# A cross-layer recommender tower: one exact pair of layer 1 becomes a split pair held in PSUM

### Which function is being tuned?

```python
e = stack([tbl_f[ids[:, f]] for f in range(32)], axis=1)      # (512, 32, 64)

def _cin_layer(h, x0, W, b):
    z = einsum('bhd,bmd->bhmd', h, x0).reshape(bsz, H * M, d)
    out = einsum('bcd,oc->bod', z, W) + b[None, :, None]
    return relu(out)

out0 = _cin_layer(e, e, W0, b0)                # 128 channels, from 32 x 32 products
next_hidden, direct0 = out0[:, :64], out0[:, 64:]
direct1 = _cin_layer(next_hidden, e, W1, b1)   # 128 channels, from 64 x 32 products
z = sum(concatenate([direct0, direct1], axis=1), axis=-1)     # (512, 192)
h = concatenate([z, dense_ctx], axis=1)                       # (512, 208)
y = relu(relu(h @ W_top1 + b_top1) @ W_top2 + b_top2) @ W_top3
```

### Which lines change?

Slot 2 of layer 1 is now split, so that two of the eight slots are exact and six are split. GpSimd still subtracts for five slots (2, 3, 5, 6, 7). The sixth, slot 4, has its product z in PSUM (zv, whose first half layer 0's zv4 uses too): DVE multiplies into it, ScalarE rounds from it, and DVE itself subtracts (low). Two pairs of GpSimd's slots (2 with 3, 5 with 6) are multiplied by one DVE instruction and rounded by one ScalarE instruction, each 128x2048. zv takes a second bank of PSUM; out0 gives one up and has a single buffer. The order of ScalarE and DVE in a step is new, and the part of the MLP that needs only zA (top_of_zA) goes ahead of the last slot of the last tile instead of ahead of all of its split slots.

```diff
-NE = 3
+GROUPS = [("exact", [0]), ("exact", [1]), ("pool", [2, 3]), ("vec", [4]), ("pool", [5, 6]), ("pool", [7])]
+GN = len(GROUPS)
+POOL_SLOTS = [j for kind, slots in GROUPS if kind == "pool" for j in slots]
+VEC = [slots[0] for kind, slots in GROUPS if kind == "vec"][0]
+POOL_GROUPS = [n for n in range(GN) if GROUPS[n][0] == "pool"]
+NE = sum(kind == "exact" for kind, _ in GROUPS)
+GROUPS_OF_HALF = [sum(slots[0] < C1 // 2 for _, slots in GROUPS), GN]
+NP, NG = len(POOL_SLOTS), len(POOL_GROUPS)
 NS = C1 - NE
 
 
...
-        z1 = sb("z1", [P, NS, 2, N])
+        z1 = sb("z1", [P, NP, 2, N])
...
-        out0 = pb("out0", [P, 2, N])
+        out0 = pb("out0", [P, N])
...
-        zv4 = pb("zv4", [P, N])
+        zv = pb("zv", [P, 2, N])
+        zv4 = zv[:, 0, :]
         wbanks = [out1[:, 0, :], out1[:, 1, :], f1[:, 0, :], f1[:, 1, :]]
-        mlp1 = [out0[:, 0, :], out0[:, 1, :], f0[:, :], zv4[:, :]]
+        mlp1 = [out0[:, :], f0[:, :], zv[:, 0, :], zv[:, 1, :]]
...
-                base, used = base_of(t), [now(C1 * (t - 2) + n * (half + 1)) for half in range(2)]
+                base, used = base_of(t), [now(GN * (t - 2) + g) for g in GROUPS_OF_HALF]
...
                 def low(k):
-                    pool.wait_ge(hi1_done, NS * (i - LAG) + k + 1)
-                    nc.gpsimd.tensor_tensor(z1_lo[:, k, :, :], z1[:, k, :, :], z1_hi[:, k, :, :].bitcast(F32),
-                                            ALU.subtract).then_inc(lo1_done, 1)
+                    s = POOL_SLOTS[k] - NE
+                    g = [n for n in range(NG) if POOL_SLOTS[k] in GROUPS[POOL_GROUPS[n]][1]][0]
+                    pool.wait_ge(hi_pool_done, NG * (i - LAG) + g + 1)
+                    nc.gpsimd.tensor_tensor(z1_lo[:, s, :, :], z1[:, k, :, :], z1_hi[:, s, :, :].bitcast(F32),
+                                            ALU.subtract).then_inc(lo_pool_done, 1)
 
                 if model >= LAG:
                     low(0)
+                    low(1)
                 if model + UNROLL < TILES:
                     for j in range(GJ):
                         gather(idx_now[:, buf, j:j + 1], buf, j)
                 if model >= LAG:
-                    for k in range(1, NS):
+                    for k in range(2, NP):
                         low(k)
...
-            def high(t, model, k):
-                act.wait_ge(mult1_done, C1 * t + NE + k + 1)
+            def high(t, model, g):
+                kind, slots = GROUPS[g]
+                a, n = slots[0] - NE, len(slots)
+                act.wait_ge(mult1_done, GN * t + g + 1)
                 if model > 0:
-                    act.wait_ge(prod1_done, C1 * (t - 1) + NE + k + 1)
-                nc.scalar.activation(z1_hi[:, k, :, :], z1[:, k, :, :], ACT.Copy).then_inc(hi1_done, 1)
+                    act.wait_ge(prod1_done, C1 * (t - 1) + slots[-1] + 1)
+                if kind == "pool":
+                    k = POOL_SLOTS.index(slots[0])
+                    nc.scalar.activation(z1_hi[:, a:a + n, :, :], z1[:, k:k + n, :, :], ACT.Copy).then_inc(hi_pool_done, 1)
+                else:
+                    nc.scalar.activation(z1_hi[:, a, :, :], zv[:, :, :], ACT.Copy).then_inc(hi_vec_done, 1)
 
             def body(i, model):
                 t, mt = i - LAG, model - LAG
+                if mt >= 2:
+                    sums1(t - 2, mt - 2)
+                if mt >= 1:
+                    high(t - 1, mt - 1, 5)
+                if mt >= 0:
+                    fixed1(t, mt)
                 if 1 <= model <= TILES:
                     hidden(i - 1, model - 1)
                 if model < TILES:
                     act.wait_ge(mult0_done, 3 * i + 3)
                     if model > 0:
                         act.wait_ge(prod0_done, 3 * i)
-                    nc.scalar.activation(z04[:, :], zv4[:, :], ACT.Copy).then_inc(hi0_done, 1)
+                    nc.scalar.activation(z04[:, :], zv4, ACT.Copy).then_inc(hi0_done, 1)
+                if 1 <= model <= TILES:
+                    sums0(i - 1)
                 if model + 1 < TILES:
                     fixed0(i + 1, model + 1)
                 if mt >= 0:
-                    high(t, mt, 0)
-                if 1 <= model <= TILES:
-                    sums0(i - 1, model - 1)
-                if mt >= 0:
-                    high(t, mt, 1)
-                    high(t, mt, 2)
-                if mt >= 1:
-                    sums1(t - 1, mt - 1)
-                if mt >= 0:
-                    high(t, mt, 3)
-                    high(t, mt, 4)
-                if 0 <= mt + 1 < TILES:
-                    fixed1(t + 1, mt + 1)
+                    for g in range(NE, GN - 1):
+                        high(t, mt, g)
 
             steps(act, body)
+            high(TILES - 1, TILES - 1, 5)
+            sums1(TILES - 2, TILES - 2)
+            act.wait_ge(sum1_done, TILES - 1)
             sums1(TILES - 1, TILES - 1)
...
+            def low(t):
+                dve.wait_ge(hi_vec_done, t + 1)
+                a = VEC - NE
+                nc.vector.tensor_tensor(z1_lo[:, a, :, :], zv[:, :, :], z1_hi[:, a, :, :].bitcast(F32),
+                                        ALU.subtract).then_inc(lo_vec_done, 1)
+
+            def mult1(t, mt, g):
+                kind, slots = GROUPS[g]
+                j, n = slots[0], len(slots)
+                if kind == "exact":
+                    dst = z1x[:, j:j + 1, :, :]
+                    if mt > 0:
+                        dve.wait_ge(prod1_done, C1 * (t - 1) + j + 1)
+                elif kind == "pool":
+                    k = POOL_SLOTS.index(j)
+                    dst = z1[:, k:k + n, :, :]
+                    if mt > 0:
+                        dve.wait_ge(lo_pool_done, NP * (t - 1) + k + n)
+                else:
+                    dst = zv[:, :, :].unsqueeze(1)
+                nc.vector.tensor_tensor(dst, s1[:, mt % 2, j:j + n, :].unsqueeze(2).broadcast_to([P, n, 2, N]),
+                                        f1[:, :, :].unsqueeze(1).broadcast_to([P, n, 2, N]), ALU.mult).then_inc(mult1_done, 1)
 
             def body(i, model):
+                t, mt = i - LAG, model - LAG
+                buf = model % 2
                 if model < TILES:
-                    buf = model % 2
                     dve.wait_ge(s0_in[buf], landed(i, model, 2, S0S))
                     dve.wait_ge(f0_done, i + 1)
                     for k in range(2):
@@ -445,32 +488,35 @@
                             dve.wait_ge(prod0_done, 3 * (i - 1) + k + 1)
                         nc.vector.tensor_tensor(z0[:, k, :, :], s0[:, buf, 2 * k:2 * k + 2, :],
                                                 f0[:, :].unsqueeze(1).broadcast_to([P, 2, N]), ALU.mult).then_inc(mult0_done, 1)
-                    if model > 0:
+                if model < TILES:
+                    if mt >= 1:
+                        dve.wait_ge(lo_vec_done, t)
+                    elif model > 0:
                         dve.wait_ge(lo0_done, i)
-                    nc.vector.tensor_tensor(zv4[:, :], s0[:, buf, 4, :], f0[:, :], ALU.mult).then_inc(mult0_done, 1)
+                    nc.vector.tensor_tensor(zv4, s0[:, buf, 4, :], f0[:, :], ALU.mult).then_inc(mult0_done, 1)
 
                 def low0():
                     if model < TILES:
                         dve.wait_ge(hi0_done, i + 1)
                         nc.vector.tensor_tensor(z04[H:P, :], zv4[H:P, :], z04[H:P, :].bitcast(F32), ALU.subtract).then_inc(lo0_done, 1)
 
-                t, mt = i - LAG, model - LAG
                 if mt < 0:
                     low0()
                     return
                 dve.wait_ge(f1_done, t + 1)
-                for j in range(C1):
-                    if j in (0, C1 // 2):
-                        dve.wait_ge(s1_in[mt % 2][j // (C1 // 2)], landed(t, mt, 2, S1S))
-                    dst = z1x[:, j, :, :] if j < NE else z1[:, j - NE, :, :]
-                    if mt > 0 and j < NE:
-                        dve.wait_ge(prod1_done, C1 * (t - 1) + j + 1)
-                    elif mt > 0:
-                        dve.wait_ge(lo1_done, NS * (t - 1) + j - NE + 1)
-                    nc.vector.tensor_tensor(dst, s1[:, mt % 2, j, :].unsqueeze(1).broadcast_to([P, 2, N]), f1[:, :, :],
-                                            ALU.mult).then_inc(mult1_done, 1)
-                    if j == 4:
-                        low0()
+                dve.wait_ge(s1_in[mt % 2][0], landed(t, mt, 2, S1S))
+                for g in range(3):
+                    mult1(t, mt, g)
+                low0()
+                if model < TILES:
+                    dve.wait_ge(lo0_done, i + 1)
+                elif mt > 0:
+                    dve.wait_ge(lo_vec_done, t)
+                dve.wait_ge(s1_in[mt % 2][1], landed(t, mt, 2, S1S))
+                mult1(t, mt, 3)
+                mult1(t, mt, 4)
+                low(t)
+                mult1(t, mt, 5)
...
-                if model == 1:
-                    pe.wait_ge(dense_done, 1)
```

(55 more changed lines are left out.)

### What does the profiler show before the change?

How to read it: one execution, slowest core, us unless ns; L and a number is a source line. 1 busy time by engine, 2 the same in 40 slices (tenths; PEclk the granted TensorE clock), 3 DMA queues, 4 the chain that set the end, 5 groups by cost and what they waited for, 6 DMA issues and landing times.

```text
span 1073.2 us, 15852 instructions
## 1 busy us (share of the span) xinstructions
PE 1042.0 (97%) x3325; PEld 629.6 (59%) x3325; DVE 839.9 (78%) x813; ACT 806.3 (75%) x2642; POOL 886.3 (83%) x514
## 2 busy tenths in 40 slices
PE   3799999999999999999999999999999999999998
PEld 2355566566566556656656656655665665665564
DVE  3688788788788878878878877887887887888660
ACT  2577877787787787778778778778877877877862
POOL 4298988988988888898898898889889889887772
PEclk8899999999999999999999999999999999999999
DMA  6988888888888888888888888888888888888620
GB/s 203 407 280 290 299 257 273 308 251 272 297 278 255 289 288 268 272 305 259 265 304 258 271 290 286 258 284 303 251 275 308 253 269 296 277 260 277 192 56 0
DMA packets 89425, 283.92 MB, mean 265 GB/s; under 512 B 12401, under 2 KB 29553, under 8 KB 64706
## 3 DMA queue, kind: packets, MB, share of 16 engines
q1 hardware_dynamic: 84354, 279.52, 78.5%
q0 software_dynamic: 4096, 4.20, 1.5%
q10 hardware_dynamic: 960, 0.03, 0.1%
HBM read 241.77 MB, written 8.39 MB: 233 GB/s over the span
## 4 chain that ended last, share of the span: by engine, by line
PE 94%; DMA 3%; POOL 1%; ACT 1%; DVE 1%; issue 0%; SPq 0%; POOLq 0%
PE out L537 41%; PE out L527 30%; PE out L510 20%; PE out L516 1%; POOL z_lo L294 1%; DMA hid<-hid 1%; DMA s<-x_dram 1%; PE f L564 1%; DMA emb<-in_tables,idx 0%; POOL emb L276 0%; DVE z1x L470 0%; ACT junk L354 0%; DMA idx<-in_ids 0%; DMA x_dram<-emb 0%; PE out L560 0%
## 5 line engine op out<-in xcount | busy, mean ns | idle before, releaser
L294 POOL TENSOR_TENSOR z_lo<-z,z_hi 128x1024 fp32r<-128x1024 f32 x320 | 753.7, 2384 | 129.1 <-ACT z_hi L362 128.0
L470 DVE TENSOR_TENSOR z<-s,f 128x1024 f32<-128x1024 f32 x320 | 372.6, 1214 | 1.9
L362 ACT ACTIVATE z_hi<-z 128x1024 fp32r<-128x1024 f32 x320 | 326.7, 1069 | 47.7 <-DVE z L470 40.2
L527 PE MATMUL out<-z1x,w1x 128*128 128x512 f32 x768 | 341.8, 595 | 3.1 <-DVE z1x L470 3.1
L470 DVE TENSOR_TENSOR z1x<-s,f 128x1024 f32<-128x1024 f32 x192 | 226.8, 1218 | 79.0 <-ACT f L337 71.9
L537 PE MATMUL out<-z_hi,w_hi 128*128 128x512 f32 x640 | 255.1, 399 | 3.9 <-POOL z_lo L294 3.9
L527 PEld LDWEIGHTS out<-z1x,w1x 128*128 128x128 f32 x768 | 146.4, 191 | 187.4 <-issue 187.0
L537 PE MATMUL out<-z_lo,w_hi 128*128 128x512 f32 x640 | 253.7, 396 | 0.0
L537 PE MATMUL out<-z_hi,w_lo 128*128 128x512 f32 x640 | 253.5, 396 | 0.0
L510 PE MATMUL out<-z,w0x 128*128 128x512 f32 x512 | 234.4, 601 | 10.3 <-DVE z L446 10.3
L446 DVE TENSOR_TENSOR z<-s,f 128x1024 f32<-128x1024 f32 x128 | 156.0, 1221 | 110.2 <-PE out L510 100.8
(11 more groups left out here) (63 smaller groups left out, 299.1 us busy)
## 6 DMA issues: line engine op xcount, KB each, us to landing
s<-x_dram SPq DMA_DIRECT2D x192, 1024.0 KB, 8.7
hid<-hid SPq DMA_DIRECT2D x128, 256.0 KB
x<-x_dram SPq DMA_DIRECT2D x64, 256.0 KB, 4.0
s<-x_dram SPq DMA_DIRECT2D x64, 256.0 KB, 7.1
x_dram<-emb SPq DMA_DIRECT2D x64, 128.0 KB
emb<-in_tables,idx_now POOLq DMA_INDIRECT x120, 6.3
z<-in_L_rec_W SPq DMA_DIRECT2D x1, 1024.0 KB, 6.9
z<-in_L_rec_W SPq DMA_DIRECT2D x1, 512.0 KB, 4.2
```

What stands on the lines that cost most here:

```text
L294: nc.gpsimd.tensor_tensor(z1_lo[:, k, :, :], z1[:, k, :, :], z1_hi[:, k, :, :].bitcast(F32), ALU.subtract).then_inc(lo1_done, 1)
L362: nc.scalar.activation(z1_hi[:, k, :, :], z1[:, k, :, :], ACT.Copy).then_inc(hi1_done, 1)
L470: nc.vector.tensor_tensor(dst, s1[:, mt % 2, j, :].unsqueeze(1).broadcast_to([P, 2, N]), f1[:, :, :], ALU.mult).then_inc(mult1_done, 1)
L527: last = nc.tensor.matmul(out1[:, model % 2, :], w1x[:, j, h, :], z1x[:, j, h, :], start=(j == 0 and h == 0), stop=False)
```

### How fast was the old version?

| | before |
|---|---|
| median of three runs | 1075.78 us (1075.38 to 1078.65) |
| the profiled execution's own time | 1075.02 us |
| its span in the profile | 1073.2 us |
| TensorE (PE) busy | 1042.0 us, 97% |
| VectorE (DVE) busy | 839.9 us, 78% |
| ScalarE (ACT) busy | 806.3 us, 75% |
| GpSimd (POOL) busy | 886.3 us, 83% |
| chain that ended last, PE by line | L537 41%, L527 30%, L510 20% |

### What was predicted before the run?

TensorE was taken to set the pace: from 1075.8 us before, 20.3 us saved over 64 tiles, less 1 us given back at start and end, gave 1056.5 us, with a range of 1053.5 to 1066.

### What happened to the run time?

The edit saved 1.6% of the run time.

The changed kernel takes 1059.51 us (median of four runs, 1059.08 to 1059.60), the kernel before 1075.58 us in the runs beside it. The ratio is 0.9841, with a 95% interval of 0.9826 to 0.9856: 1.6% faster, 16.1 us.

A forecast was written before the change was run, and what follows sets the result against it.

The forecast's parts named there:

- The cost of a pair: Layer 1 on TensorE: exact pair 1.717 us, split pair 1.400, taking 0.317 us off a step, 20.3 us over 64 tiles.
- No other engine becomes the limit: In a step of 15.50 us, DVE at 14.3, GpSimd 13.8 and ScalarE 13.4 us busy all stay below TensorE.
- The subtraction's price: DVE's added 128x1024 subtraction in layer 1's slot 4, estimated at 1.2 us from the multiply of that size.
- The strongest case against: DVE's subtraction, ScalarE's rounding and f1's refill form a ring of 16.2 us a step, 1100 us total; slower given 0.07.
- The single out0: Layer 0's next products wait for the previous tile's sums; about 4 us of ScalarE work hidden behind 8.4 us of split pairs.
- The term that was mis-sized: First steps without split work behind out0's wait, and stricter ScalarE and DVE order at the end, together give back 1 us.

### Why was the prediction right, and which term was too small?

**The main cause.** The kernel became 16.1 us faster (1075.58 to 1059.51 us) because TensorE sets the pace of every step, and one pair of layer 1 costs it less in split form: 1.39 us for six fp32r passes instead of 1.72 us for two exact fp32 products. The step went from 15.82 to 15.49 us, 20.0 us over the 60 steps in the middle, and TensorE's blocks (0.23, 8.39, 3.43 and 3.43 us) fill the new step without a gap. With the split alone in the kernel before, TensorE also made a step in 15.51 us wherever GpSimd had no gathers to issue. The Trainium skill, FP8 and Floating Point Precision, says that true fp32 takes 4 passes through the array. The trace agrees: an exact 128x512 product takes 0.858 us (3.43 us for four), so a quarter of it is 0.214 us, next to 0.233 us for an fp32r pass (8.39 us for 36). Three passes are cheaper than four, if dearer each.

**The cost of a pair.** The prediction took the exact block of 5.15 us for three pairs and the split block of 7.00 us for five, and got 0.317 us a step; measured were 0.333 us. The gain in the middle was sized right to 5%.

**No other engine becomes the limit.** Forecast were busy times of 14.3 us for DVE, 13.4 for ScalarE and 13.8 for GpSimd in a step of 15.50; measured were 14.1, 13.3 and 13.8. This was the step that could have failed, and it holds only as the change was built. With the sixth slot given to GpSimd like the others, the kernel took 1137.45 us, since GpSimd needs 16.87 us a step. With DVE's slot kept in SBUF it took 1068.53 us (layer 0's output out0 in two buffers) or 1071.17 us (in one, as in the change).

**The subtraction's price.** The forecast took 1.2 us for DVE's subtraction, from the multiply of the same size; 1.218 us was measured. The multiply too has one of its inputs in PSUM, but the prediction did not name this as a condition, and it is one. With z in SBUF the same instruction took 2.998 us on average, and GpSimd's pair beside it 5.70 instead of 4.75 us. The Trainium skill, SBUF — State Buffer, Who interferes with whom, says that a DVE instruction with two SBUF inputs contends with a GpSimd instruction that reads SBUF, and calls this contention an exclusive lock. The trace agrees: DVE's instructions that began 0.46, 1.22 and 1.99 us behind GpSimd's took 3.01, 2.24 and 1.45 us, so each ended 3.44 to 3.47 us after GpSimd's start. Once it waited longer, to the end of seven GpSimd subtractions in a row, and took 9.63 us.

**The strongest case against.** That was a ring of DVE's last pair, ScalarE's rounding and the refill of f1, at 16.2 us a step and 1100 us in all. It did not bind: with DVE's subtraction done twice the kernel took 1058.02 us at the same 15.49 us a step.

**The single out0.** In the steady state ScalarE's reading of out0 was said to be hidden behind six split pairs, and it was: ScalarE was done with out0 at 649.0 us, and layer 0's next products began at 653.7. Between two kernels that differ in out0 alone (with DVE's slot in SBUF) it was 0.01 us a step. In the first steps it was said to cost part of 1 us; there the same two kernels differ by 1.3 us, which is little above the 0.9 us between two traces of equal work.

**The term that was mis-sized** is the 1 us that the start and the end together were to give back. The gain of 0.333 us for all 64 tiles would be 21.3 us, and the profiles differ by 15.6, so 5.7 us went back. The start grew by 1.95 us and the end by 2.45, 4.4 us in all, where the four tiles in them should have saved 1.3. At the end, the MLP's products with zB (which wait for the last sums of layer 1) took 6.56 us at a granted clock of 0.53 (mostly 1.2 GHz), against 3.54 us at 1.00 (2.4 GHz) before. These 3.0 us came from the granted clock, not from a longer wait or from added work: the products are the same, and the idle time ahead of them is 2.6 us in both. The change did move the MLP's products with zA to just ahead of the last slot, and in all five traces with them there the zB products took 5.2 us or more. With the zA products two slots earlier, four runs of one program were 1057.1, 1057.8, 1062.0 and 1062.4 us, and the one profiled had the 3.54 us; but with six slots subtracted by GpSimd, and zA earlier still, they took 5.24 us. How much of the 3.0 us the change itself brings is not settled. Neither is the cause of the 1.95 us at the start: with the multiplies single again, layer 0's block of step 3 started at 65.01 us instead of 65.06, while its blocks of steps 1 and 2 took 6.50 and 5.83 us instead of 5.59 and 5.37. The gain over the 64 tiles was 1.0 us larger than forecast and what went back 4.7 us larger, so a part of this miss cancelled. The sum said 19.3 us and the runs gave 16.1; the range of 1053.5 to 1066 us holds the time.

### What carries over to other kernels?

Where one engine runs without a gap, price a trade on it by the blocks of the chain of waits, not by the mean length of an instruction. Two groups of the kernel before, exact products and split passes, show why (busy us, mean ns, idle before):

```profile
L527 PE MATMUL out<-z1x,w1x 128*128 128x512 f32 x768 | 341.8, 595 | 3.1 <-DVE z1x L470 3.1
L537 PE MATMUL out<-z_hi,w_hi 128*128 128x512 f32 x640 | 255.1, 399 | 3.9 <-POOL z_lo L294 3.9
```

By these means an exact pair (four records of 595 ns) and a split pair (six of 396 to 399 ns) are both 2.4 us, and the change would look worthless; the chain gave 1.72 and 1.40 us. Then add the moved work to each other engine's busy time per step, and compare with the new, shorter step; here GpSimd had 1.7 us to spare for work of 2.4 us, and DVE had 2.4 us for work of 1.2. Which memory the operands stand in can decide that second check, since with z in PSUM DVE's subtraction took 1.2 us, and with it in SBUF 3.0 us and the whole kernel 9 to 12 us more.

### What was not expected of the hardware?

- DVE's subtraction of 128x1024 takes 1.218 us with one input in PSUM and on average 2.998 us with both in SBUF, while GpSimd subtracts; single ones took from 1.4 us up, the shorter the later they began behind GpSimd's. Once DVE waited until GpSimd had finished seven in a row, and took 9.63 us. GpSimd's mean over all its subtractions goes from 2398 to 2595 ns.
- The wide multiply saves little: 2284 ns for 128x2048 against two of 1214 ns, and in the whole kernel DVE's busy time was 917.9 us with single ones against 911.3 us, 52 ns for each wide one.
- The same four zB products, behind an idle time of TensorE of 2.6 us, took 3.54 us in two traces, 6.56 us in one, and about 5.2 us in five others, by the clock that was granted. The start differs in the same way: two traces of kernels that do the same work up to there have step 3 at 65.06 and 65.95 us.
